# Gated attention with a routed expert layer: the projection, running sums and weights change engines, and the masks are cut in quarters

### Which function is being tuned?

```
x: 8 batches x 256 tokens x 128;  ctx: 8 x 64 x 128;  16 heads of width 8
h    = layernorm(x)
q    = h @ Wq;  k, v = concat(ctx, h) @ Wkv           # 320 keys per batch
dots = q k^T / sqrt(8), masked where key > query + 64
x    = x + tanh(g_xattn) * (softmax(dots) @ v @ Wout + bout)
n    = layernorm(x)
top2 = the 2 largest of n @ Wg + bg (8 experts), w = softmax of the two
slot = running count of each expert's tokens; an expert takes 320 at most
x    = x + tanh(g_ffn) * sum over the two of w * expert(n)
       expert(n) = (silu(n @ W1) * (n @ W2)) @ W3
```

### What does the change do?

ScalarE copies the projected tokens out of PSUM and GpSimd adds them to the tokens; the factor tanh(g) is multiplied into the output weights once, at the start. GpSimd also takes the difference of the two best logits, the running sums of the expert counts and the two weights, with a power of -1 in place of the reciprocal. The scores with queries in the rows are computed in query halves with only the keys that a half can see, except for the first two pairs, and the mask is added in quarters. Most places in the engines' orders are different.

```diff
-        AT_S1 = (-32, -28, -24, -21)
-        AT_MAX = (-28, -27, -23, -18)
+        AT_S1 = (-33, -31, -26, -21)
+        AT_MAX = (-31, -24, -21, -18)
-        AT_MROW = -11
-        AT_S2 = (0, 4, 8, 11)
-        AT_EXP = (2, 7, 10, 15)
-        AT_SEL = (1, 14)
-        AT_PV = (21, 22, 25, 27, 29)
-        AT_OTS = 31
+        AT_MROW = -14
+        AT_S2 = (-1, 6, 8, 11)
+        AT_EXP = (2, 6, 12, 14)
+        AT_SEL = (5, 11)
+        AT_PV = (24, 26, 27, 28, 29)
+        AT_OTS = 33
...
-        AT_ATTC = 41
-        AT_PROJ = 41
-        AT_X1 = 44
-        AT_STAT = (49, 49)
-        AT_RSTD = 49
-        AT_H2T = 58
+        AT_ATTC = 39
+        AT_PROJ = 42
+        AT_YSUM = 44
+        AT_X1 = 39
+        AT_STAT = (47, 48)
+        AT_RSTD = 46
+        AT_H2T = 55
...
-        AT_TOP = (63, 63, 65, 65, 67, 72, 73, 79)
-        AT_E01 = 70
-        AT_POS = 78
-        AT_DEST = (70, 79, 80, 81, 82)
-        AT_SENT = (93, 95, 101, 103)
+        AT_TOP = (61, 61, 63, 69, 71, 74)
+        AT_D01 = 58
+        AT_RUN = 70
+        AT_E01 = 66
+        AT_GATES = 67
+        AT_POS = 76
+        AT_DEST = (78, 79, 80, 81)
+        AT_SENT = (84, 86, 92, 94)
...
+            nc.gpsimd.tensor_scalar(wos[:, :], wos[:, :], tgx[:, 0:1], None, ALU.mult).then_inc(wos_scaled, 1)
+            nc.gpsimd.memset(minus1[:, :], -1.0).then_inc(pow_set, 1)
...
+            def add_projection(b):
+                pool.wait_ge(ysum_done, b + 1)
+                pool.wait_ge(bias_added, b + 1)
+                v = beside(b, 0, D)
+                nc.gpsimd.tensor_tensor(v, ysum[:, :].rearrange("p (t d) -> p t d", t=2), v, ALU.add
+                                        ).then_inc(x1_done, 1)
+
+            def difference(b):
...
+                nc.gpsimd.tensor_tensor(d01[:, :], top[:, :, 1], top[:, :, 0], ALU.subtract).then_inc(d01_ready, 1)
+
+            def running_sums(b):
+
+                pool.wait_ge(lab_ready, b + 1)
...
+                nc.gpsimd.tensor_tensor(run1[:, :], run[:, b % 2, :], lab[:, b % 2, 0, :], ALU.add).then_inc(run_done, 1)
+                pool.wait_ge(run_done, 2 * b + 1)
+                nc.gpsimd.tensor_tensor(run[:, (b + 1) % 2, :], run1[:, :], lab[:, b % 2, 1, :], ALU.add
+                                        ).then_inc(run_done, 1)
+
+            def gates(b):
+
+                g = S_GATES * b
+                pool.wait_ge(e01_done, b + 1)
...
+                nc.gpsimd.tensor_scalar(s01[:, :], e01[:, :], 1.0, 1.0, ALU.mult, ALU.add).then_inc(gates_done, 1)
+                pool.wait_ge(gates_done, g + 1)
+                nc.gpsimd.tensor_tensor(w0, s01[:, :], minus1[:, :], ALU.pow).then_inc(gates_done, 1)
+                pool.wait_ge(gates_done, g + 2)
+                nc.gpsimd.tensor_tensor(w1, w0, e01[:, :], ALU.mult).then_inc(gates_done, 1)
...
+            def projected(b):
+                act.wait_ge(y_ready, b + 1)
+                if b >= 1:
+                    act.wait_ge(x1_done, b)
+                nc.scalar.copy(ysum[:, :], MISC).then_inc(ysum_done, 1)
...
-                    nc.vector.scalar_tensor_tensor(v, MISC.rearrange("p (t d) -> p t d", t=2), tgx[:, 0:1], v,
-                                                   ALU.mult, ALU.add).then_inc(x1_done, 1)
...
-                    nc.vector.tensor_tensor(d01[:, :], top[:, :, 1], top[:, :, 0], ALU.subtract).then_inc(d01_ready, 1)
...
-                if step == 6:
-                    dve.wait_ge(lab_ready, b + 1)
-                    nc.vector.tensor_tensor(run1[:, :], run[:, b % 2, :], lab[:, b % 2, 0, :], ALU.add
-                                            ).then_inc(route, 1)
...
-                    nc.vector.tensor_tensor(run[:, (b + 1) % 2, :], run1[:, :], lab[:, b % 2, 1, :], ALU.add
-                                            ).then_inc(route, 1)
...
-                    nc.vector.tensor_scalar(s01[:, :], e01[:, :], 1.0, None, ALU.add).then_inc(wts_done, 1)
...
-                    nc.vector.reciprocal(beside(b, C_W, 1)[:, :, 0], s01[:, :]).then_inc(wts_done, 1)
...
-                    nc.vector.tensor_tensor(beside(b, C_W + 1, 1)[:, :, 0], beside(b, C_W, 1)[:, :, 0], e01[:, :], ALU.mult)
...
-                for bank, r in heads:
-                    nc.tensor.matmul(bank[:, 0:192], queries_of(r, gp)[:, g0 + p, i, 0:128],
-                                     keys_of(r, gp)[:, g0 + p, i, 0:192], start=True, stop=False)
-                for bank, r in heads:
-                    nc.tensor.matmul(bank[:, 192:512], queries_of(r, gp)[:, g0 + p, i, 128:256],
-                                     keys_of(r, gp)[:, g0 + p, i, :], start=False, stop=False)
...
+                whole = n < 2
+                parts_ = ((0, 128),) if whole else ((0, 64), (64, 128))
+                for t, c0 in ((0, 0), (1, 192)):
+                    for q0, q1 in parts_:
+                        for bank, r in heads:
+                            k1 = M + 128 * t + q1
+                            nc.tensor.matmul(bank[q0:q1, c0:c0 + k1], queries_of(r, gp)[:, g0 + p, i, 128 * t + q0:128 * t + q1],
+                                             keys_of(r, gp)[:, g0 + p, i, 0:k1], start=(t == 0), stop=False)
+                for half_, width in ((0, 128 if whole else 64), (1, 64)):
+                    for bank, h in heads:
+
+                        mk = maskb[h, 0:width]
+                        q0, q1 = (0, 128) if whole else (64 * half_, 64 * half_ + 64)
+                        dst = bank[q0:q1, M + 64 * half_:M + 64 * half_ + width]
+                        c = nc.tensor.matmul(bass.AP(tensor=dst.tensor, offset=dst.offset,
+                                                     ap=[dst.ap[0], [320, 2], [1, width]]),
+                                             halves[h, half_ if whole else 0, 0:q1 - q0],
+                                             bass.AP(tensor=mk.tensor, offset=mk.offset, ap=[mk.ap[0], [0, 2], [1, width]]),
+                                             start=False, stop=(half_ == 1 or not whole))
```

More of the change, by code:

```diff
@@ L116, in flamingo_gated_block @@
         e01 = sb("e01", [128, 2])
+        minus1 = sb("minus1", [128, 2])
+        ysum = sb("ysum", [128, N])
         s01 = sb("s01", [128, 2])
@@ L202, in flamingo_gated_block @@
         bias_scaled = sem("bias_scaled")
+        wos_scaled = sem("wos_scaled")
+        ysum_done = sem("ysum_done")
+        run_done = sem("run_done")
+        pow_set = sem("pow_set")
+        gates_done = sem("gates_done")
         bias_added = sem("bias_added")
@@ L272, in flamingo_gated_block @@
         stored = sem("stored")
-        S_ROUTE = 7
-        S_WTS = 5
+        S_ROUTE = 5
+        S_WTS = 3
+        S_GATES = 3
         S_STAT = 2 * TILES
@@ L282, in flamingo_gated_block @@
         SL = 16
-        AT_S1 = (-32, -28, -24, -21)
-        AT_MAX = (-28, -27, -23, -18)
+        AT_S1 = (-33, -31, -26, -21)
+        AT_MAX = (-31, -24, -21, -18)
         AT_SPLIT = -16
         AT_MT = -13
-        AT_MROW = -11
-        AT_S2 = (0, 4, 8, 11)
-        AT_EXP = (2, 7, 10, 15)
-        AT_SEL = (1, 14)
-        AT_PV = (21, 22, 25, 27, 29)
-        AT_OTS = 31
-        AT_OT = 34
-        AT_INV = 34
-        AT_NORM = 35
-        AT_ATTT = 39
-        AT_ATTC = 41
-        AT_PROJ = 41
-        AT_X1 = 44
-        AT_STAT = (49, 49)
-        AT_RSTD = 49
-        AT_H2T = 58
-        AT_H2C = 59
-        AT_LG = 60
-        AT_TOP = (63, 63, 65, 65, 67, 72, 73, 79)
-        AT_E01 = 70
-        AT_POS = 78
-        AT_DEST = (70, 79, 80, 81, 82)
-        AT_SENT = (93, 95, 101, 103)
+        AT_MROW = -14
[4 more added lines that the diff above has]
+        AT_OTS = 33
+        AT_OT = 33
+        AT_INV = 33
+        AT_NORM = 37
+        AT_ATTT = 39
+        AT_ATTC = 39
[5 more added lines that the diff above has]
+        AT_H2T = 55
+        AT_H2C = 57
+        AT_LG = 56
+        AT_TOP = (61, 61, 63, 69, 71, 74)
[6 more added lines that the diff above has]
+        AT_SENT = (84, 86, 92, 94)
         LATE = B - 2
-        LATE_TOP = tuple(3 * SL + 12 + i // 2 for i in range(8))
+        LATE_TOP = tuple(3 * SL + 12 + i // 2 for i in range(6))
+        LATE_D01 = 3 * SL + 13
+        LATE_RUN = 3 * SL + 15
         LATE_E01 = 3 * SL + 14
+        LATE_GATES = 4 * SL
         LATE_POS = 3 * SL + 15
-        LATE_DEST = (3 * SL + 15, 4 * SL, 4 * SL + 1, 4 * SL + 1, 4 * SL + 2)
+        LATE_DEST = (4 * SL, 4 * SL + 1, 4 * SL + 1, 4 * SL + 2)
         LATE_SENT = ((4 * SL + 3, 4 * SL + 4, 4 * SL + 20, 4 * SL + 21), (4 * SL + 3, 4 * SL + 4, 4 * SL + 5, 4 * SL + 6))
@@ L585, in select @@
                                         pattern=[[0, UP], [1, 128]], channel_multiplier=-1).then_inc(sel_done, 1)
+            def add_projection(b):
[5 more added lines that the diff above has]
+            def difference(b):
+                pool.wait_ge(route, S_ROUTE * b + 2)
+                if b >= 1:
+                    pool.wait_ge(e01_done, b)
```

(74 more changed lines are left out.)

### Where does the old version spend its time?

How to read it: one execution, slowest core, us unless ns; L and a number is a source line. 1 busy time by engine, 2 the same in 40 slices (tenths; PEclk the granted TensorE clock), 3 DMA queues, 4 the chain that set the end, 5 groups by cost and what they waited for, 6 DMA issues and landing times.

```text
span 268.0 us, 6452 instructions
## 1 busy us (share of the span) xinstructions
PE 228.3 (85%) x2422; PEld 141.5 (53%) x2422; DVE 176.9 (66%) x629; ACT 122.5 (46%) x215; POOL 150.3 (56%) x205
## 2 busy tenths in 40 slices
PE   1697898999998989989898997679899999999920
PEld 1586543455555555555464443324577767777610
DVE  6588799899999989899897335240543555445410
ACT  6368706677767667666776641120312322123100
POOL 7749823555554858657474864763006644456552
PEclk9999999999999999999999999979999999999995
DMA  7244404874314243622000100102544535553220
GB/s 205 52 117 114 133 10 126 260 217 141 117 55 120 67 131 89 206 67 71 9 18 20 52 13 10 53 6 55 135 138 105 128 69 130 138 108 59 19 21 5
DMA packets 30078, 24.05 MB, mean 90 GB/s; under 512 B 3881, under 2 KB 27203, under 8 KB 30048
## 3 DMA queue, kind: packets, MB, share of 16 engines
q1 hardware_dynamic: 24560, 19.08, 25.0%
q0 software_dynamic: 4288, 3.98, 8.0%
q10 hardware_dynamic: 1200, 0.59, 0.7%
HBM read 9.34 MB, written 5.98 MB: 57 GB/s over the span
## 4 chain that ended last, share of the span: by engine, by line
PE 36%; DVE 27%; issue 10%; POOL 10%; DMA 8%; ACT 5%; SPq 2%; POOLq 1%; DVEq 0%
DVE mx L823 8%; PE PS L1164 6%; PE PS L1338 6%; PE PS L1325 5%; DVE mx L822 4%; PE PS L1327 4%; DMA out<-kst 4%; PE PS L1147 3%; POOL out L637 3%; DMA kst<-kst 2%; PE PS L1128 2%; POOL answers L602 2%; PE PS L1094 2%; ACT pt L696 2%; POOL rstd L505 1%
## 5 line engine op out<-in xcount | busy, mean ns | idle before, releaser
L696 ACT ACTIVATE pt<-PS 128x1024 f32<-128x1024 f32 x64 | 65.5, 1024 | 22.3 <-PE PS L1147 21.7
L637 POOL DMA_INDIRECT out<-kst x24 | 36.6, 1524 | 42.9 <-DVE kst L1026 38.0
L823 DVE TENSOR_REDUCE mx<-PS 128x2 f32<-128x640 f32 x64 | 52.1, 814 | 0.0
L581 POOL TENSOR_SCALAR_AFFINE_SELECT pt<-pt 128x512 f32<-128x512 f32 x32 | 21.4, 668 | 46.4 <-ACT pt L696 46.1
L1164 PE MATMUL PS<-pt,vp 128*32 128x256 f32 (+2 forms) x768 | 39.6, 315 | 0.0
L602 POOL DMA_INDIRECT answers<-xs,dest x32 | 32.1, 1004 | 12.3 <-issue 6.7
L822 DVE TENSOR_REDUCE mx<-PS 128x2 f32<-128x384 f32 x64 | 35.2, 550 | 5.5 <-PE PS L1128 5.3
L754 ACT ACTIVATE kst<-PS 128x320 f32<-128x320 f32 x32 | 14.0, 437 | 46.2 <-PE PS L1327 45.5
L1094 PE MATMUL PS<-ones 128*128 128x512 bf16 x112 | 31.7, 398 | 1.2 <-DVE mx L823 0.9
L1147 PE MATMUL PS<-qst,kst 64*128 64x256 bf16 (+2 forms) x384 | 25.3, 237 | 3.3 <-ACT pt L696 2.9
L996 DVE TENSOR_TENSOR kst<-PS,kst 128x320 f32<-128x320 f32 x32 | 15.7, 492 | 18.1 <-ACT kst L754 17.0
(11 more groups left out here) (134 smaller groups left out, 369.3 us busy)
## 6 DMA issues: line engine op xcount, KB each, us to landing
kp<-in_w SPq DMA_DIRECT2D x24, 256.0 KB, 3.5
kst<-kp SPq DMA_DIRECT2D x18, 160.0 KB, 2.8
qst<-qp SPq DMA_DIRECT2D x18, 128.0 KB, 2.4
answers<-blank POOLq DMA_DIRECT2D x4, 340.0 KB, 4.2
kst<-answers SPq DMA_DIRECT2D x8, 136.0 KB, 2.4
out<-xs SPq DMA_DIRECT2D x4, 256.0 KB
kst<-kp SPq DMA_DIRECT2D x12, 80.0 KB, 2.1
kst<-kst SPq DMA_DIRECT2D x3, 320.0 KB, 5.2
```

What stands on the lines that cost most here:

```text
L581: nc.gpsimd.affine_select(out=last, in_=last, compare_op=ALU.is_ge, fill=0.0, base=64, pattern=[[0, UP], [0, 2], [1, 64]], channel_multipl ...
L637: nc.gpsimd.indirect_dma_start(out=tokens, out_offset=bass.IndirectOffsetOnAxis(ap=ex[0:n, e, s, D:D + 1].bitcast(u32), axis=0), in_=yr[0: ...
L696: nc.scalar.activation(pt[:, U % 2, 2 * p:2 * p + 2, :], PS[:, 4:6, :], ACT.Exp, scale=SCALE).then_inc(exp_done, 1)
L823: nc.vector.tensor_reduce(mx[:, U % 2, 1, 2 * p:2 * p + 2], PS[:, a:a + 2, 192:512], axis=AX.X, op=ALU.max).then_inc(max_done, 1)
```

### What were the times without the change?

| what | value |
|---|---|
| time, median of 3 runs | 269.49 us (269.47 to 269.77) |
| profiled execution, its own time | 269.73 us |
| span in its trace | 268.0 us |
| TensorE busy | 228.3 us (85%) |
| VectorE busy | 176.9 us (66%) |
| GpSimd busy | 150.3 us (56%) |
| ScalarE busy | 122.5 us (46%) |
| share of the chain that ended last | TensorE 36%, VectorE 27%, GpSimd 10%, DMA 8%, ScalarE 5% |

### What happened to the run time?

Run time went up by 1.2%.

The change makes the kernel slower: 273.43 us (median of 10 executions, 271.67 to 276.11) against 269.64 us, ratio 1.0122 with a 95% interval of 1.0079 to 1.0165. Each ratio here compares the fast executions of the two kernels alone, so it differs a little from that of the medians. The forecast was 262.5 us. The profiled execution of the changed kernel took 272.01 us, near the short end of its executions, that of before 269.73; so the two traces cover 2.3 of the 3.8 us.

The account below looks back on a forecast made before the run. The prediction took the attention's chain between VectorE, the tightest engine, and TensorE as the bound. From 269.5 us it took 5 for the attention and 2 for the tail: 262.5 us, 8 times in 10 within 257.5 to 267.5.

Parts of the forecast that it names:

- VectorE freed by 1.67 us a batch: Attention: residual add (475 ns), second running sum (280 ns) and five smaller operations leave VectorE, about 1.67 us per batch.
- GpSimd gains 2.4 us a batch: Attention: GpSimd gains an add, a power and five small operations, from 10.1 to 12.5 us per batch, under the period.
- The quarters take 0.9 us a batch off TensorE: Attention scores: if both query halves overlap, a score goes from 0.39 to 0.28 us, 0.9 us per batch off TensorE.
- 0.9 us a batch over 5.5 batches, 5 us: Attention: 0.9 us counted of a possible 1.6 per batch, for engine crossings and the projection's longer way; 5 us in all.
- The tail gains 2 us: Tail: two sends, 1.28 us each, no longer precede the last batch's normalization on GpSimd; up to 2.5 us, 2 counted.
- The weights on GpSimd break even in the tail: Tail: the weights on GpSimd run beside the destinations and about break even.
- The rival: Attention: in-order GpSimd waits for the projection, delaying selections for value matmuls; 1.2 us per batch, about 275 us; slower 0.12.

### Why was the prediction wrong?

The forecast was 262.5 us, 7 us faster; measured were 273.43 us against 269.64, 1.2% slower.

**The main cause.** The new places lose more at the two ends of the attention than the shorter batches gain: 2.1 us up to the first projection and 2.1 us between the last two, against 1.4 us from the first to the sixth. Both losses are there with the new places and nothing else (first projection at 67.1 us in place of 65.5, the last two 14.4 us apart in place of 12.1). The moved work and the new places need each other to shorten a batch, and the quarters cost on top. With the places of before, the moved work made the kernel 5.1% slower (285.38 us); the new places without the moved work made it 3.1% slower (278.70); both without the quarters 0.55% slower (271.88); the quarters alone 0.58% slower (271.15).

**VectorE freed by 1.67 us a batch: the size was off.** The sum took mean durations of small operations. These overlap their neighbours, and part of what was freed was lost beside GpSimd (the cast of the maxima took 0.35 us in the median, before 0.17). In one batch VectorE was busy 14.39 us before and 13.53 after, 0.86 less (windows of one batch, before and after: stretch, length; PE, PEld, DVE, ACT, POOL busy (count); clock, DMA, GB/s):

```profile
111.47:126.94 15.47, 13.84 (x239) 8.42 (x236) 14.39 (x54) 10.25 (x15) 9.98 (x15) 1.00 0.34 109
```
```profile
111.12:125.94 14.82, 13.52 (x269) 8.03 (x273) 13.53 (x47) 10.49 (x16) 12.20 (x22) 1.00 0.40 133
```

In the chain of the kernel before, the operations that were to go took this much (their means are 280, 157 and 221 ns):

```profile
113.96 0.32 DVE run L928
114.28 0.08 DVE xs L939
...
114.52 0.12 DVE xs L949
```

**GpSimd gains 2.4 us a batch: about right.** It was busy 9.98 us in a batch before and 12.20 after, 2.2 more.

**The quarters take 0.9 us a batch off TensorE: wrong in size, and in sign for the time.** The four quarters do overlap; two scores in a row take 0.34 us each in place of 0.48. A score that stands alone gets its first matmul 0.10 us later, and loses what it saved. TensorE was busy 13.84 us in a batch before and 13.52 after, and the start came 1.0 us earlier when the changed kernel got its whole masks back.

**0.9 us a batch over 5.5 batches, 5 us: this is the step that failed, with the tail.** A batch went from 15.44 to 14.82 us, so 0.6. With the same new places the moved work took 1.9 us off a batch (16.7 with it on VectorE, 14.8 without), but the places themselves cost 1.3 (16.7 against 15.4), as one cast of VectorE then ends with GpSimd's selects, after 1.70 us in place of 0.17; with the work moved as well it takes 0.16. Nor did 5.5 batches get shorter: the first two steps between projections changed by +0.4 and 0.0 us, the next three by -0.5 to -0.6. From the first to the sixth projection only 1.4 us came of it. After the change no engine is full: in a batch of 14.82 us VectorE is busy 13.53, TensorE 13.52, GpSimd 12.20. The chain goes through both in turn; the value matmuls now follow the turned tokens, and those wait for a normalization on VectorE:

```profile
117.13 0.24 DVE rec L917
...
117.40 0.37 DVE work L927 x2
...
117.90 0.41 PE PS L1272 x2
...
118.64 0.57 PE PS L1212 x8
```

**The start, which the forecast left out, lost 2.1 us.** The first projection moved from 65.5 to 67.6 us. Six small operations of VectorE that take 0.18 us when undisturbed took 0.66 to 0.67 in the chain, each until a GpSimd instruction ended: 4.0 us in all, before 2.0. With whole masks in the changed kernel they took 2.0 us again and the first projection came at 66.6 us, so this blocking goes with 1.0 of the 2.1 us; what makes the other 1.1 us is open. With the places of before and whole masks the first projection came at 65.6 us; with the new places and nothing else it came at 67.1, with four of the six blocked (0.67 to 0.68 us).

**The tail gains 2 us, since two sends no longer stand before the last normalization: given back.** The last normalization's factor was ready 4.1 us after the last projection began, before 5.3, so it came earlier, as forecast, but the span from the sixth projection to the experts grew from 46.9 to 48.6 us. In it, 2.1 us were lost between the last two projections. That gap is 14.0 to 14.4 us in the changed kernel, with whole masks and with the new places alone, and 12.1 before and with the quarters alone: it comes with the new places. What holds it in TensorE is open: the last unit's value matmuls are modelled to end at 166.38 us, the copy that waits for them starts at 168.42, and the trace names no releaser. These matmuls also began 1.8 us later behind the seventh projection than before, in order behind the turned tokens; but when the old order of these two was put back, they began as early as before and the copy still came 11.0 us behind that projection (before 8.8), so that order alone doesn't explain it.

**The weights on GpSimd break even in the tail: wrong by about 0.8 us.** The last destinations were there at 178.97 us, the first send began at 181.15, behind the weights. With this work back on VectorE for the last two batches the send began 1.0 us earlier, of which 0.2 were there before the last residual add; the time, 272.71 us, is not clearly different from 273.43.

**The rival** was GpSimd standing in order before selects that the value matmuls need. This is what the moved work did with the old places (+5.1%). In the changed kernel it was not the main loss.

Open: of the 3.8 us between the medians the two profiled executions show 2.3. The executions of the changed kernel go from 271.67 to 276.11 us, and nothing here shows where the longer ones lose it.

### What carries over to other kernels?

Work taken off a busy engine is worth what its busy time in one period falls by, not the sum of the operations' mean durations, and then only if every place around it still fits; measure the moves and the new order each without the other before adding their gains. When work goes from VectorE to GpSimd, look at which VectorE casts and SBUF-to-SBUF operations will run beside it: they may wait for its end. Small tile shapes shorten TensorE's time where several such groups stand side by side, not where each is entered from another shape.

### What did the hardware show that was not expected?

- A VectorE cast of 128x4 numbers lasted 1.70 us, from within an indirect DMA issue of GpSimd (to 113.06) through two selects to 114.34: it ended with a gapless run of three GpSimd instructions, not with the one that ran when it began. The same cast of the next batch took 1.70 us too.
- Entering 64x64 tiles from 64x128 tiles put TensorE's first matmul 0.10 us later (0.33 against 0.23 us after the group before it began).
- In the tail the granted clock was at its lower level for a few microseconds earlier than before: in 145 to 176 us it was 0.94 on average, before 0.99. From about 170.5 to 173.5 us it was 0.50 (1.2 GHz), before from about 176 to 179. It fell just after TensorE had stood idle for 1.44 and 0.69 us; an idle time of 2.63 us later on (to 182.39) was not followed by a fall. At the lower level the last projection's four matmuls took 1.06 us in place of 0.71:

```profile
168.85 0.44 PE L1246 MATMUL PS<-ident,work 128*128 128x128 f32 x2 [1.44 <-ACT work L774]
...
170.41 0.69 PE L1254 MATMUL PS<-ident,work 128*128 128x128 f32 x2 [0.69 <-DVE work L927]
...
171.74 1.06 PE L1263 MATMUL PS<-wos,work 128*128 128x128 f32 x4
```
